# Twelve loads that keep one DMA stream full: half-size int32 loads from SyncE in place of converted ones from GpSimd

## The chip, the cores and the metric

The kernel runs on one core of one Trainium2 chip. The metric is the device time of one execution in microseconds. The kernel before was timed three times.

## The reference

The input x is a 1024 x 12500 matrix of int32 zeros and ones, W a 12500 x 16 matrix of float32. With m = (x > 0) as numbers:

```
s = m @ W                                  # 1024 x 16
q = m @ sum(W * W, axis=-1)                # 1024
y = 0.5 * (sum(s * s, axis=-1) - q)        # 1024
```

So x must be read once, 51.2 MB of it, and everything else is small.

## The kernel before

The host lays x out so that the 12500 fields lie across 128 partitions in 97 chunks of 128 fields, plus a remainder. A chunk is 1024 numbers of int32 on each partition. The 97 chunks are 76 main ones and a tail of 21. Batch entries are handled as 8 tiles of 128.

**Loads.** SyncE issues two loads of int32 at the very start, ahead of the block (L121): the first brings the weights, the remainder and 4 chunks, the second 8 chunks (`PLAIN_LOADS = [4, 8]`, both into `x_plain`). GpSimd waits for the first of them, then issues the remaining 64 main chunks as four loads of 16 chunks, which the DMA converts from int32 to bf16 on the way (L148). They go alternately into the two buffers `x_half0` and `x_half1`, each 16 x 1024 bf16 wide. Load b with b at 2 or above waits until the masks of load b-2 have been made, which frees its buffer. Between loads 1 and 2 GpSimd copies the weights (L143). Behind the last of the four it issues the tail, also converted: five loads (8, 6, 4, 2 and 1 chunks; L154) for 7 of the 8 batch tiles, into the space of `x_plain`, and four (L160) for the last tile into `x_last`.

**Weights.** VectorE makes the squares and sums (L171, L174) and splits each weight into three bf16 parts (L177 to L183), once the first load is there; it needs GpSimd's copy for the split.

**Masks and products.** VectorE turns x into bf16 masks with a compare (L186) and TensorE multiplies them with the weights (L266). The mask buffer `masks_all` has two slots of one pair of chunks each (`PAIR = 2`, `RING = 2`). For `x_plain` one instruction fills both slots (4 chunks) and so waits until TensorE has used both; for `x_half` one instruction fills one slot (2 chunks, 2048 columns) and waits for that slot alone (`mask_used`). TensorE does 16 products on a pair. `mask_ready` counts pairs made. The wait of VectorE on a half load stands in a hardware loop over `TURNS` and, inside, over the pairs of the buffer.

**End.** After the tail's last pair VectorE sums seven tiles, then the short masks of the last tile (`mask_last`) and their products follow, the last sums are taken (L236 to L259), and SyncE stores y (L135).

Of the kernel before, what the change touches and what calls it, by code (L numbers as in the profile page):

```python
# [10 lines left out]
BF16 = mybir.dt.bfloat16  # L11
I32 = mybir.dt.int32

P = 128
BATCH = 1024
# [21 lines left out]

PLAIN_LOADS = [4, 8]
PLAIN = sum(PLAIN_LOADS)
HALF = 16  # L40
TURNS = 2

PAIR = 2
RING = 2
# [1 line left out]
PLAIN_PAIRS = PLAIN // PAIR  # L46
HALF_PAIRS = HALF // PAIR
PAIRS = MAIN // PAIR
# [9 lines left out]
def build(nc: bass.Bass, x: bass.AP, out: bass.AP):  # L58

    FACTORS = 16  # L60
# [4 lines left out]
    X_AT = LEFT_AT + LEFT  # L65
    assert x.shape[1] == X_AT + CHUNKS * BATCH
    assert MAIN == PLAIN + 2 * TURNS * HALF and all(k % QUAD == 0 for k in PLAIN_LOADS + [HALF])
    assert PAIRS % RING == TRUNK_PAIRS % RING == 0
    assert sum(TRUNK_LOADS) == sum(LAST_LOADS) == TRUNK_PAIRS * PAIR + 1 == TAIL

    with ExitStack() as ctx:
        def sb(name, shape, dt):
            return ctx.enter_context(nc.sbuf_tensor(name, shape, dt))

        def sem(name):
            return ctx.enter_context(nc.semaphore(name))

        x_plain = sb("x_plain", [P, X_AT + PLAIN * BATCH], I32)
        x_half = [sb(f"x_half{h}", [P, HALF * BATCH], BF16) for h in range(2)]

        masks_all = sb("masks_all", [P, LEFT + QUAD * BATCH], BF16)
        masks = masks_all[:, LEFT:LEFT + QUAD * BATCH].rearrange("p (s c) -> p s c", s=RING)
        w = x_plain[:, W_AT:LEFT_AT].bitcast(F32).rearrange("p (c f) -> p c f", f=FACTORS)
# [6 lines left out]
        wq = sb("wq", [P, ALL_CHUNKS, COLS], F32)  # L90
# [8 lines left out]
        plain_loaded = [sem(f"plain_loaded{n}") for n in range(len(PLAIN_LOADS))]  # L99
        half_loaded = [sem(f"half_loaded{h}") for h in range(2)]  # L100
# [3 lines left out]
        prep_done = sem("prep_done")  # L104
        mask_ready = sem("mask_ready")
# [24 lines left out]
        with nc.Block() as block:  # L130

            @block.sync
            def _(sp):
                sp.wait_ge(close_done, CLOSE_STEPS)
                sp.dma_start(out, y[:, :]).then_inc(out_stored, 16)  # L135

            @block.gpsimd
            def _(pool):

                pool.wait_ge(plain_loaded[0], 16)  # L140
                for b in range(2 * TURNS):
                    if b == 2:
                        nc.gpsimd.tensor_copy(wq[:, :, 0:FACTORS], w).then_inc(prep_done, 1)  # L143
                    if b >= 2:

                        pool.wait_ge(mask_ready, PLAIN_PAIRS + (b - 1) * HALF_PAIRS)
                    at = X_AT + (PLAIN + b * HALF) * BATCH
                    pool.dma_start(x_half[b % 2][:, :], x[:, at:at + HALF * BATCH]).then_inc(half_loaded[b % 2], 16)  # L148


                c = 0
                for n, k in enumerate(TRUNK_LOADS):
                    at = X_AT + MAIN * BATCH + c * TRUNK
                    pool.dma_start(x_trunk[:, c * TRUNK:(c + k) * TRUNK],  # L154
                                   x[:, at:at + k * TRUNK]).then_inc(trunk_loaded[n], 16)
                    c += k
                c = 0
                for n, k in enumerate(LAST_LOADS):
                    at = X_AT + MAIN * BATCH + TAIL * TRUNK + c * P
                    pool.dma_start(x_last[:, c * P:(c + k) * P], x[:, at:at + k * P]).then_inc(last_loaded[n], 16)  # L160
                    c += k

            @block.vector
            def _(dve):
# [32 lines left out]

                with dve.Fori(0, TURNS, 1) as turn:
                    for h in range(2):
# [149 lines left out]
```

## Time and profile before

| | |
|---|---|
| median of 3 runs | 127.4 us (127.38 to 127.41) |
| the profiled execution | 127.51 us |
| its span, first to last instruction | 126.2 us |
| DMA packets' time, share of 16 engines' span | 97.6% (83.3% GpSimd's queue, 14.3% SyncE's) |
| read from HBM | 52.06 MB, 413 GB/s over the span |
| VectorE busy | 49.2 us (39%) |
| TensorE busy | 39.4 us (31%) |

Queue q0 holds what GpSimd issues, q1 what SyncE issues. The sizes of issues and the GB/s count bytes written: for a converted load they are half of the bytes read. In windows, a packet's whole time is booked in the window in which it starts, so short windows give shares above 1 or of 0. PE is TensorE, DVE is VectorE, POOL is GpSimd, SP is SyncE; a q behind the name is that engine's queue of instructions that aren't counted as busy. L12 is line 12 of the kernel.

### The profile page before, as it was taken

How to read it: one execution, taken by the hardware profiler on the slowest of the kernel's cores; microseconds unless marked ns; L12 is line 12 of the kernel's file. 1: busy time of each engine (PE TensorE's matmuls, PEld its weight loads, DVE VectorE, ACT ScalarE, POOL GpSimd, SP SyncE). 2: the span in 40 equal slices, each digit the busy share in tenths (PEclk: the TensorE clock that was granted, in tenths of full speed). 3: DMA queues.
4: the chain of work that ended last, by engine and by line, in shares of the span. 5: the costliest groups of instructions: out<-in, count | busy, mean ns of one | idle time of the engine just before them, and what ended most of it. 6: DMA issues, size and time to landing. Idle time of an engine off the chain costs nothing.

```text
span 126.2 us, 2054 instructions
## 1 busy us (share of the span) xinstructions
PE 39.4 (31%) x812; PEld 35.2 (28%) x812; DVE 49.2 (39%) x60; POOL 8.9 (7%) x18
## 2 busy tenths in 40 slices
PE   0000000150045971000783000684000594447553
PEld 0000000040044861000773000574000483446441
DVE  0005999800646670001680000762000665423553
POOL 0005400000000001000008800000000000000000
PEclk9999999999999998555555555555555559555555
DMA  4999995998977997997797799799779998999990
GB/s 131 425 491 436 395 332 166 332 291 208 332 166 166 280 218 166 197 301 166 166 332 166 166 301 197 166 208 291 166 166 239 218 218 185 218 215 208 208 198 5
DMA packets 2304, 29.78 MB, mean 236 GB/s; under 512 B 512, under 2 KB 896, under 8 KB 1280
## 3 DMA queue, kind: packets, MB, share of 16 engines
q0 software_dynamic: 1872, 22.28, 83.3%
q1 hardware_dynamic: 432, 7.50, 14.3%
HBM read 52.06 MB, written 0.00 MB: 413 GB/s over the span
## 4 chain that ended last, share of the span: by engine, by line
DMA 84%; DVE 5%; PE 5%; POOL 2%; issue 2%; another core or an unknown queue 1%; DVEq 0%
DMA x_plain<-x_dram 47%; DMA x_half<-x_dram 38%; PE acc L266 5%; DVE masks_all L186 3%; POOL x_half L148 1%; DVE mask_last L186 1%; POOL x_plain L154 1%; DVE sums L236 1%; DVE sums L246 0%; DVE halves L259 0%; DVEq L186 0%; DVEq L204 0%; DVEq L223 0%; DVEq L130 0%
## 5 line engine op out<-in xcount | busy, mean ns | idle before, releaser
L266 PE MATMUL acc<-wq_parts,masks_all 128*128 (+2 forms) x791 | 37.9, 219 | 83.3 <-DVE masks_all L186 83.0
L266 PEld LDWEIGHTS acc<-wq_parts,masks_all 128*128 128x128 bf16 (+2 forms) x791 | 34.2, 118 | 86.9 <-issue 86.7
L186 DVE TENSOR_SCALAR masks_all<-x_half 128x2048 bf16 x32 | 21.9, 694 | 44.3 <-DMA x_half<-x_dram 37.1
L186 DVE TENSOR_SCALAR masks_all<-x_plain 128x1792 bf16<-128x1792 bf16 (+4 forms) x11 | 13.3, 1217 | 17.6 <-DMA x_plain<-x_dram 12.9
L148 POOL DMA_DIRECT2D x_half<-x_dram x4 | 2.3, 566 | 62.8 <-DVE masks_all L186 52.3
L171 DVE SCALAR_TENSOR_TENSOR w_sq<-x_plain 128x1584 f32<-128x1584 f32 x1 | 1.8, 1808 | 10.7 <-DMA x_plain<-x_dram 10.7
L154 POOL DMA_DIRECT2D x_plain<-x_dram x5 | 2.7, 556 | 0.0
L160 POOL DMA_DIRECT2D x_last<-x_dram x4 | 2.2, 592 | 0.0
L183 DVE TENSOR_TENSOR wq_parts<-wq_rest,wq_parts 128x1683 bf16<-128x1683 f32 x1 | 1.9, 1917 | 0.0
L179 DVE TENSOR_TENSOR wq_rest<-wq,wq_parts 128x1683 f32<-128x1683 f32 x1 | 1.9, 1911 | 0.0
L266 PE MATMUL acc<-wq_parts,mask_last 128*128 128x51 bf16 x21 | 1.5, 222 | 1.5 <-DVE mask_last L186 1.3
L177 DVE CAST wq_parts<-wq 128x1683 bf16<-128x1683 f32 x1 | 1.9, 1910 | 0.0
L181 DVE CAST wq_parts<-wq_rest 128x1683 bf16<-128x1683 f32 x1 | 1.9, 1906 | 0.0
L174 DVE TENSOR_REDUCE wq<-w_sq 128x99 f32<-128x1584 f32 x1 | 1.8, 1804 | 0.0
L143 POOL COPY wq<-x_plain 128x1584 f32<-128x1584 f32 x1 | 1.7, 1722 | 0.0
L266 PEld LDWEIGHTS acc<-wq_parts,mask_last 128*128 128x128 bf16 x21 | 1.0, 118 | 1.9 <-DVE mask_last L186 1.9
L186 DVE TENSOR_SCALAR mask_last<-x_last 128x1280 bf16<-128x1280 bf16 (+3 forms) x4 | 1.2, 332 | 0.6 <-DMA x_last<-x_dram 0.6
L236 DVE TENSOR_REDUCE sums<-acc 128x119 f32<-128x357 f32 (+1 forms) x2 | 0.7, 370 | 0.8 <-PE acc L266 0.8
L225 DVE MEMSET masks_all<- 128x256 uint32 x1 | 0.3, 272 | 1.3 <-DMA x_plain<-x_dram 1.3
L246 DVE SCALAR_TENSOR_TENSOR sums<-sums 128x112 f32<-128x112 f32 x1 | 0.3, 275 | 0.0
L252 DVE TENSOR_REDUCE y<-sums 128x7 f32<-128x119 f32 x1 | 0.3, 271 | 0.0
L259 DVE CUSTOM_DVE_ANT_0 halves<-sums 128x16 f32<-128x16 f32 x1 | 0.2, 235 | 0.0
(5 smaller groups left out, 0.5 us busy)
## 6 DMA issues: line engine op xcount, KB each, us to landing
x_half<-x_dram POOLq DMA_DIRECT2D x4, 4096.0 KB, 31.2
x_plain<-x_dram SPq DMA_DIRECT2D x1, 4096.0 KB, 31.3
x_plain<-x_dram SPq DMA_DIRECT2D x1, 3224.0 KB, 10.0
x_plain<-x_dram POOLq DMA_DIRECT2D x1, 1792.0 KB, 39.1
x_plain<-x_dram POOLq DMA_DIRECT2D x1, 1344.0 KB, 45.0
x_plain<-x_dram POOLq DMA_DIRECT2D x1, 896.0 KB, 48.8
x_plain<-x_dram POOLq DMA_DIRECT2D x1, 448.0 KB, 50.4
x_last<-x_dram POOLq DMA_DIRECT2D x1, 320.0 KB, 52.0
```

The source lines that it names most:

```text
L148: pool.dma_start(x_half[b % 2][:, :], x[:, at:at + HALF * BATCH]).then_inc(half_loaded[b % 2], 16)
L154: pool.dma_start(x_trunk[:, c * TRUNK:(c + k) * TRUNK], x[:, at:at + k * TRUNK]).then_inc(trunk_loaded[n], 16)
L160: pool.dma_start(x_last[:, c * P:(c + k) * P], x[:, at:at + k * P]).then_inc(last_loaded[n], 16)
L171: nc.vector.scalar_tensor_tensor(out=w_sq[:, :, :], in0=w, scalar=-0.5, in1=w, op0=ALU.mult, op1=ALU.mult).then_inc(sq_done, 1)
L174: nc.vector.tensor_reduce(wq[:, :, FACTORS], w_sq[:, :, :], AX_X, ALU.add).then_inc(prep_done, 1)
L177: nc.vector.tensor_copy(part(0), wq[:, :, :]).then_inc(prep_done, 1)
L179: nc.vector.tensor_tensor(wq_rest[:, :, :], wq[:, :, :], part(0), ALU.subtract).then_inc(prep_done, 1)
L181: nc.vector.tensor_copy(part(1), wq_rest[:, :, :]).then_inc(prep_done, 1)
L183: nc.vector.tensor_tensor(part(2), wq_rest[:, :, :], part(1), ALU.subtract).then_inc(prep_done, 1)
L186: return nc.vector.tensor_scalar(dst, src, 0.0, None, ALU.is_gt)
L236: return nc.vector.tensor_reduce(sums[:, j:j + k, :], acc[:, j:j + k, 0:PARTS * COLS].rearrange("p j (t f) -> p j f t", t=PARTS), AX_X, AL ...
L266: return nc.tensor.matmul(acc[:, j, 0:PARTS * COLS], mask, weights, start=start, stop=stop, skip_group_check=True)
```

## The change

The 64 chunks between the first twelve and the tail are no longer converted. They come in eight loads of 8 chunks as int32, issued by SyncE; the two buffers keep their bytes (8 x 1024 int32 in place of 16 x 1024 bf16). GpSimd copies the weights as soon as the first load is there, then waits until the masks of the seventh of the eight loads have been made, and issues the tail. The mask instruction for a pair now reads int32; its code and that of TensorE is otherwise unchanged, as the loops follow from `HALF` and `TURNS`.

```diff
-HALF = 16
-TURNS = 2
+HALF = 8
+TURNS = 4
...
-        x_half = [sb(f"x_half{h}", [P, HALF * BATCH], BF16) for h in range(2)]
+        x_half = [sb(f"x_half{h}", [P, HALF * BATCH], I32) for h in range(2)]
...
             @block.sync
             def _(sp):
+                for b in range(2 * TURNS):
+                    if b >= 2:
+                        sp.wait_ge(mask_ready, PLAIN_PAIRS + (b - 1) * HALF_PAIRS)
+                    at = X_AT + (PLAIN + b * HALF) * BATCH
+                    sp.dma_start(x_half[b % 2][:, :], x[:, at:at + HALF * BATCH]).then_inc(half_loaded[b % 2], 16)
                 sp.wait_ge(close_done, CLOSE_STEPS)
...
             @block.gpsimd
             def _(pool):
                 pool.wait_ge(plain_loaded[0], 16)
-                for b in range(2 * TURNS):
-                    if b == 2:
-                        nc.gpsimd.tensor_copy(wq[:, :, 0:FACTORS], w).then_inc(prep_done, 1)
-                    if b >= 2:
-                        pool.wait_ge(mask_ready, PLAIN_PAIRS + (b - 1) * HALF_PAIRS)
-                    at = X_AT + (PLAIN + b * HALF) * BATCH
-                    pool.dma_start(x_half[b % 2][:, :], x[:, at:at + HALF * BATCH]).then_inc(half_loaded[b % 2], 16)
+                nc.gpsimd.tensor_copy(wq[:, :, 0:FACTORS], w).then_inc(prep_done, 1)
+                pool.wait_ge(mask_ready, PLAIN_PAIRS + (2 * TURNS - 1) * HALF_PAIRS)
```

## Rows read from the trace of the kernel before

**Rows 1.** The page: DMA over 40 slices, its queues, and HBM bytes.
```profile
DMA  4999995998977997997797799799779998999990
...
q0 software_dynamic: 1872, 22.28, 83.3%
q1 hardware_dynamic: 432, 7.50, 14.3%
HBM read 52.06 MB, written 0.00 MB: 413 GB/s over the span
```

**Rows 2.** The chain of waits in order of time: start us, us, what.
```profile
0.74 9.97 DMA x_plain<-x_dram
...
11.01 0.66 POOL x_half L148
11.67 47.46 DMA x_half<-x_dram
59.13 0.03 issue
...
60.15 0.14 issue
60.29 0.89 PE acc L266 x16
...
65.73 0.71 DVE masks_all L186
66.44 0.28 issue
66.72 0.53 POOL x_half L148
...
68.28 48.77 DMA x_plain<-x_dram
```

**Rows 3.** Windows: length, busy of PE, PEld, DVE, POOL, PEclk, DMA share, GB/s.
```profile
1.00:1.70 0.70, 0.00 (x0) 0.00 (x0) 0.00 (x0) 0.00 (x0) 1.00 0.00 0
1.70:2.00 0.30, 0.00 (x0) 0.00 (x0) 0.00 (x0) 0.00 (x0) 1.00 3.86 946
...
2.60:10.20 7.60, 0.00 (x0) 0.00 (x0) 0.00 (x0) 0.00 (x0) 1.00 0.99 427
...
13.00:14.00 1.00, 0.00 (x0) 0.00 (x0) 1.00 (x1) 0.91 (x1) 1.00 1.21 524
14.00:14.80 0.80, 0.00 (x0) 0.00 (x0) 0.77 (x2) 0.00 (x0) 1.00 0.00 0
14.80:15.20 0.40, 0.00 (x0) 0.00 (x0) 0.40 (x1) 0.00 (x0) 1.00 5.13 1311
```

**Rows 4.** Timeline, first part: start us, us, instruction, [idle before, releaser].
```profile
10.74 1.81 DVE L171 SCALAR_TENSOR_TENSOR w_sq<-x_plain 128x1584 f32<-128x1584 f32 x1 [10.74 <-DMA x_plain<-x_dram]
...
12.19 1.72 POOL L143 COPY wq<-x_plain 128x1584 f32<-128x1584 f32 x1
12.58 1.80 DVE L174 TENSOR_REDUCE wq<-w_sq 128x99 f32<-128x1584 f32 x1
...
22.08 2.69 DVE L186 TENSOR_SCALAR masks_all<-x_plain 128x4864 bf16<-128x4864 int32 x1
...
24.91 2.08 PE L266 MATMUL acc<-wq_parts,masks_all 64*128 64x51 bf16 x48 [24.91 <-DVE masks_all L186]
32.53 2.29 DVE L186 TENSOR_SCALAR masks_all<-x_plain 128x4096 bf16<-128x4096 int32 x1 [7.77 <-DMA x_plain<-x_dram]
...
36.68 2.29 DVE L186 TENSOR_SCALAR masks_all<-x_plain 128x4096 bf16<-128x4096 int32 x1 [1.85 <-PE acc L266]
...
40.15 1.38 DVE L186 TENSOR_SCALAR masks_all<-x_half 128x2048 bf16 x2 [1.18 <-PE acc L266]
```

**Rows 5.** Timeline, two later landings of 16-chunk loads and the first of the tail.
```profile
59.45 1.30 DVE L186 TENSOR_SCALAR masks_all<-x_half 128x2048 bf16 x2 [12.30 <-DMA x_half<-x_dram]
...
78.93 1.29 DVE L186 TENSOR_SCALAR masks_all<-x_half 128x2048 bf16 x2 [12.50 <-DMA x_half<-x_dram]
...
98.21 1.30 DVE L186 TENSOR_SCALAR masks_all<-x_half 128x2048 bf16 x2 [12.29 <-DMA x_half<-x_dram]
...
106.48 0.27 DVE L225 MEMSET masks_all<- 128x256 uint32 x1 [1.29 <-DMA x_plain<-x_dram]
```

**Rows 6.** Groups by line and shape: x, busy us, mean ns, idle before.
```profile
L186 DVE TENSOR_SCALAR masks_all<-x_half 128x2048 bf16 x32 | 21.9, 694 | 44.3 <-DMA x_half<-x_dram 37.1 <-PE acc L266 7.2
L186 DVE TENSOR_SCALAR masks_all<-x_plain 128x4096 bf16<-128x4096 int32 x2 | 4.6, 2294 | 9.6 <-DMA x_plain<-x_dram 7.8 <-PE acc L266 1.9
...
L186 DVE TENSOR_SCALAR masks_all<-x_plain 128x4864 bf16<-128x4864 int32 x1 | 2.7, 2686 | 0.0
...
L177 DVE CAST wq_parts<-wq 128x1683 bf16<-128x1683 f32 x1 | 1.9, 1910 | 0.0
```

**Rows 7.** DMA issues: KB written each, us from issue to landing.
```profile
x_plain<-x_dram SPq DMA_DIRECT2D x1, 4096.0 KB, 31.3
x_plain<-x_dram SPq DMA_DIRECT2D x1, 3224.0 KB, 10.0
...
out_dram<-y SPq DMA_DIRECT2D x1, 4.0 KB, 1.4
```

## The prediction

> **What bounds the kernel now.** I read the page first. Its slices show DMA at 0.7 to 0.9 from the second to the last but one, and the two queues' packets fill 83.3% + 14.3% = 97.6% of sixteen engines' span [rows 1]. VectorE and TensorE are far from full. The chain of waits says the same: after the start it is two long pieces of DMA, 47.46 us and 48.77 us, with about 8 us of VectorE, TensorE and GpSimd between them that only shows who issued the next load [rows 2]. So one question decides: does the stream of packets stay without holes, and does it run at the same rate?
>
> For the rate I read windows and the distance of landings. Two 16-chunk converted loads land 78.93 - 59.45 = 19.48 us and 98.21 - 78.93 = 19.28 us apart [rows 5]. 16 chunks are 16 x 128 x 1024 x 4 = 8.39 MB read, so that is 431 to 435 GB/s, and 9.7 us for 8 chunks. SyncE's int32 loads, alone in the queue from 2.6 to 10.2 us, run at 427 GB/s, where bytes written and read are the same [rows 3]. The rate goes by bytes read, converted or not.
>
> **The change, part by part.**
>
> *Rate of the 64 chunks.* 8 loads x 9.7 us in place of 4 x 19.4 us: 0. Bounds: 427 against 433 GB/s on 33.6 MB is +1.1 us; from the shares of the queues, q0 moves 44.56 MB read in 83.3% and q1 7.50 MB in 14.3% [rows 1], 0.535 against 0.524 MB per percent, but q1 carries the start-up. I take 0, as the window begins in the middle of packets.
>
> *Masks.* A pair of 2048 columns costs 694 ns from bf16. From int32, 4096 columns cost 2294 ns and 4864 cost 2686 ns [rows 6], 0.51 ns a column above some 205 ns, so 2048 columns cost about 1.25 us. 32 pairs x 0.556 us = 17.8 us more of VectorE, 67 us in all, still under the span. The nearest slower row is the CAST at 1910 ns for 1683 columns [rows 6], which would make it 2.3 us; the same instruction on int32 is the nearer row, so I take 1.25. A slot's loop is mask 1.25 + 0.14 + 16 products 0.89 + 0.14 = 2.42 us [rows 2], a little under two masks, 2.50 us, so VectorE sets the pace: 4 pairs in 5.05 us. That is beside a load of 9.7 us. It is hidden everywhere but where the next load waits for it.
>
> *Buffers.* This is the part that costs. Each holds 8 chunks now, 9.7 us of stream, not 19.4. SyncE queues both `x_plain` loads and the first two half loads at once; q1 works them off in order, as the first `x_plain` load landed 10.0 us after its issue although the second was issued right behind it [rows 7]. With the first landing at 0.74 + 9.97 = 10.71 [rows 2], the next three land at about 20.4, 30.1 and 39.8 us. The stream then ends unless half load 2 is already queued, and that waits for the masks of half load 0. When are they made?
>
> - VectorE is busy with the weights until 22.08 as before, then the first mask ends at 24.77, and TensorE's 48 products end at 24.91 + 2.08 = 26.99 [rows 4]. 0.13 later, at 27.12, the second quad starts; it no longer waits for data, which were late before (7.77 us of idle time ahead of 32.53).
> - Quads follow at 36.68 - 32.53 = 4.15 us, and from the last quad to the first pair of a half load it takes 40.15 - 36.68 = 3.47 us [rows 4]. So the third quad starts at 31.27 and the first pair at 34.74.
> - Four pairs later, at 39.8, the masks of half load 0 are ready, just as half load 1 lands. SyncE issues half load 2 at 39.9.
>
> How long does a load take to come when nothing is queued? The first load took 9.97 us from issue for 3224 KB, 3.30 MB, which at 430 GB/s is 7.7 us: 2.3 us of start-up, which the landing of a queued load doesn't pay. So the stream loses 39.9 + 2.3 - 39.8 = 2.4 us. From below: y's store of 4 KB lands after 1.4 us [rows 7], which gives 1.5 us; the first packets start about 1 us after the issue [rows 3]. From above: masks 0.5 us later by loop steps, 2.9 us. I take 2.3, since the same kind of load on the same queue is the nearest row, less a little for a start-up that may be coldest at the very beginning. Before, GpSimd had its loads 0 and 1 queued at 12 us and load 2 at 47.4, with load 1 in flight until 59.13: no hole.
>
> The Trainium skill (DMA: Bandwidth & Descriptors, Latency and other measured facts) puts the first byte of a load from SyncE at about 600 ns, against 1 us for one from GpSimd; the trace shows 1 us or more for the former. By an estimate from that page the hole would be some 0.4 us shorter, and the time 129.5 us.
>
> *Later reloads.* From half load b's landing: 0.32 us until the mask starts (59.13 to 59.45, [rows 2, 5]), 5.05 of masks, 0.1 to the issue, 2.3 of start-up, 7.8 us in all, against 9.7 of the load in flight. Slack 1.9 us at each of the five: cost 0. The hole doesn't come back.
>
> *GpSimd.* Its weight copy moves from 12.19 to about 10.9, beside L171 in place of L174. L174 with the copy wholly beside it costs 1.80 us, as L171 does, so 0; if the two did fight, at most 1.7 us, which would delay the masks and widen the hole by as much. The weights' split needs L174 and not the copy, so nothing is gained. The tail's nine issues wait for the masks of half load 6. With that load landing at X, the masks end at X + 5.4, the issue is 0.28 later [rows 2], and GpSimd's first packets come about 3.8 us behind an issue: issued at 11.01, no long packet until 14.8, while the stream went on in short ones (sixteen of 1.21 us at 13 to 14, [rows 2, 3]). So tail packets start at X + 9.5, and half load 7 ends at about X + 9.3 to 9.7. Cost 0 to 0.5, or 1.0 if GpSimd is slow; I take 0.2. It is queued with VectorE idle. Behind that wait only the tail is queued.
>
> *The end.* Half load 7's masks end about 5.4 us after its landing, and the tail's first load (8 chunks for 7 of 8 tiles) takes 8.5 us: hidden. From there the chain is as before, shifted.
>
> Sum: 2.3 + 0.2 = 2.5 us. The profiled execution took 127.51 us, which is 0.1 above the median, so 130.0 there and 129.9 against the runs.
>
> **The rivals.**
>
> - *No hole* (0.07). The masks of load 0 would have to be ready some 2.3 us sooner, or the start-up be hidden in the DMA's own queue. The trace speaks against it: VectorE's weights, 11.4 us in a row, were never waiting for anything. Time 127.4.
> - *Holes at every reload* (0.05). If the int32 mask of a pair cost above 1.25 + 1.9/4 = 1.7 us, the slack would be gone; at 2.3 us a pair, four take 9.3 us, the first hole is 4.2 us larger, and each two of the later reloads lose 2.4 us (a buffer's own round is then 0.3 + 9.3 + 0.1 + 2.3 + 9.7 = 21.7 us against 19.4), some 6 us: about 140 us. Against it stand the three int32 rows.
> - *A hole ahead of the tail* (0.10). GpSimd's late wait makes the tail's packets 1 us or more late, on top of the forecast: 131 to 132 us. For it speaks how close the two times are.
> - *Faster, by a rate of q1 that is higher once the descriptors come from hardware* (0.04). It decides from 3% on: the 64 chunks take 77.5 us, so 3% gives back the 2.3 us. 6% would give 125.2. The row at 427 GB/s speaks against it. The Trainium skill (the same page and section) has a rule for it: GpSimd's descriptor rings lie in SBUF and are its best guess why two of the DMA engines are slower; SyncE's loads have no ring there. By that rule the change would gain; the trace has no sign of it in the totals.
>
> **How the numbers follow.** The forecast as worked out has 0.74. Its own range is 1.5 - 0 to 2.9 + 0.5: 128.9 to 130.8. The range for 8 in 10 takes some of the hole ahead of the tail: 128.7 to 131.0. What a measurement here can tell from no change is about 0.2%, 0.25 us. Slower by more than that: 0.74 + 0.05 + 0.10; same 0.07; faster 0.04.
>
> **What would show it.** In the profile after: DMA's slices show one dip at about 40 us and none before it; windows from 39.3 to 41.7 hold almost no packets; half load 2's first mask starts near 52.3; the int32 pairs of 2048 columns cost 1.25 us; the gaps between the later landings are 9.7 us; the first mask of the tail comes 2 to 3 us after 106.48 [rows 5]. Wrong would make it: landings of int32 loads at another distance than 9.7 us, masks of load 0 ready well before 39 us, or SyncE's loads being worked off in parallel so that the second `x_plain` load lands late and the whole mask chain with it.

## The result, and the profile after

The changed kernel takes 130.06 us (median of 6 runs, 129.99 to 130.41) against 127.41 us of the kernel before beside it (127.38 to 127.54): a ratio of 1.0211, 95% interval 1.0200 to 1.0223, 2.65 us slower. 129.9 had been forecast, with 128.7 to 131.0 as the range. Of the kernels below, only that with loads of 4 chunks in two buffers had executions in a slower state (150.5 and 150.8 us, the first of them the profiled one, against 146.0 and 147.7), and its ratio is that of the two faster ones.

The page of the changed kernel, answering to [rows 1]:

```profile
DMA  4999899799895999899899899899899999999990
...
HBM read 52.06 MB, written 0.00 MB: 405 GB/s over the span
```

As many bytes are read, at 405 in place of 413 GB/s over a span of 128.7 us. The slices are too coarse to show where the rest went. Windows show it (columns as in [rows 3]):

```profile
39.00:39.50 0.50, 0.50 (x13) 0.41 (x10) 0.50 (x1) 0.00 (x0) 1.00 0.02 0
39.50:40.50 1.00, 0.73 (x18) 0.69 (x16) 0.36 (x2) 0.00 (x0) 1.00 0.00 0
40.50:41.20 0.70, 0.19 (x5) 0.05 (x2) 0.70 (x1) 0.00 (x0) 1.00 2.41 655
41.20:42.00 0.80, 0.31 (x8) 0.32 (x9) 0.80 (x2) 0.00 (x0) 1.00 0.19 82
```

Between 39.0 and 40.5 us no data packet starts on any of the sixteen engines (the last ones of half load 1 have ended by 39.5). Then fourteen start within 0.7 us (655 GB/s x 0.7 us = 459 KB, fourteen of 32 KB), and the other two behind 41.2. The fourteen have 2.41 x 0.7 us x 16 = 27 us of packet time, some 1.9 us each, where a packet of 32 KB takes 1.2 in the steady stream. So the hole has two parts: a stretch without packets, and a first round in which each takes longer. The changed kernel has ten loads of x from SyncE, two plain and eight half, and the stream that they make is full but for this place. What bounds it stands in the chain (start us, us, what):

```profile
38.45 1.23 DVE masks_all L186
39.70 12.14 DMA x_half<-x_dram
```

The fourth mask of half load 0 ends at 39.7; half load 2, issued then, lands 12.14 us later, of which a queued load needs only the last 9.7. The timeline around it (start us, us, instruction, [idle before, releaser]), answering to [rows 4, 5]:

```profile
10.89 1.81 DVE L171 SCALAR_TENSOR_TENSOR w_sq<-x_plain 128x1584 f32<-128x1584 f32 x1 [10.89 <-DMA x_plain<-x_dram]
...
14.57 1.91 DVE L177 CAST wq_parts<-wq 128x1683 bf16<-128x1683 f32 x1
...
27.29 2.29 DVE L186 TENSOR_SCALAR masks_all<-x_plain 128x4096 bf16<-128x4096 int32 x1 [2.37 <-PE acc L266]
31.44 2.29 DVE L186 TENSOR_SCALAR masks_all<-x_plain 128x4096 bf16<-128x4096 int32 x1 [1.85 <-PE acc L266]
34.91 4.76 DVE L186 TENSOR_SCALAR masks_all<-x_half 128x2048 bf16 x4 [1.18 <-PE acc L266]
40.31 4.76 DVE L186 TENSOR_SCALAR masks_all<-x_half 128x2048 bf16 x4 [0.64 <-DMA x_half<-x_dram]
52.16 4.76 DVE L186 TENSOR_SCALAR masks_all<-x_half 128x2048 bf16 x4 [7.08 <-DMA x_half<-x_dram]
61.87 4.76 DVE L186 TENSOR_SCALAR masks_all<-x_half 128x2048 bf16 x4 [4.95 <-DMA x_half<-x_dram]
...
91.01 4.76 DVE L186 TENSOR_SCALAR masks_all<-x_half 128x2048 bf16 x4 [4.97 <-DMA x_half<-x_dram]
101.62 4.76 DVE L186 TENSOR_SCALAR masks_all<-x_half 128x2048 bf16 x4 [5.85 <-DMA x_half<-x_dram]
108.96 0.27 DVE L225 MEMSET masks_all<- 128x256 uint32 x1 [2.57 <-DMA x_plain<-x_dram]
```

Read it from the top. The quads start at 27.29 and 31.44, right behind TensorE, no longer behind a landing. Half load 0 is masked from 34.91 to 39.67. Half load 1 lands just after, 0.3 us ahead of its first mask at 40.31, and nothing is queued behind it. Half load 2's first mask is at 52.16, 11.85 us after that of half load 1; from there on they come 9.71 us apart. The hole is 11.85 - 9.7 = 2.15 us. The tail's first work starts at 108.96, 2.48 us after the 106.48 of before [rows 5], and everything behind it is shifted by as much: y's store is issued at 127.22, before at 124.75.

GpSimd's part in the same profile, and the windows in which its tail loads take over from half load 7:

```profile
10.92 3.15 POOL L147 COPY wq<-x_plain 128x1584 f32<-128x1584 f32 x1 [10.47 <-DMA x_plain<-x_dram]
96.08 2.79 POOL L154 DMA_DIRECT2D x_plain<-x_dram  x5 [82.02 <-DVE masks_all L186]
```
```profile
98.80:99.40 0.60, 0.00 (x0) 0.00 (x0) 0.00 (x0) 0.60 (x3) 1.00 0.00 0
99.40:100.00 0.60, 0.00 (x0) 0.00 (x0) 0.00 (x0) 0.60 (x2) 1.00 1.85 382
```

The tail is issued at 96.08. Its first data packet starts at 99.43, and sixteen of 14 KB have started by 100.0 (382 GB/s x 0.6 us = 229 KB). On each engine that is the moment in which the last data packet of half load 7 ends, so the stream has no hole here.

The mask of a pair, all 32 of them (answering to [rows 6]), against 694 ns before:

```profile
L186 DVE TENSOR_SCALAR masks_all<-x_half 128x2048 bf16 x32 | 37.8, 1224 | 34.8 <-DMA x_half<-x_dram 33.4 <-PE acc L266 1.2
```

### The profile page after: what moved, and what is told of

Same layout as the page of the kernel before. It is cut to its first block, busy times and chain, and to the rows that moved or that the text cites. A ratio compares the mean times of both kernels' runs of the same rounds, so it can differ in the third digit from the quotient of the medians.

```text
span 128.7 us, 2068 instructions
## 1 busy us (share of the span) xinstructions
PE 43.0 (33%) x812; PEld 36.9 (29%) x812; DVE 65.1 (51%) x60; POOL 8.3 (6%) x14
## 4 chain that ended last, share of the span: by engine, by line
DMA 60%; DVE 23%; PE 7%; issue 4%; POOL 3%; DVEq 2%
DMA x_half<-x_dram 32%; DMA x_last<-x_dram 20%; DVE masks_all L186 13%; DMA x_plain<-x_dram 8%; PE acc L266 7%; POOL x_plain L154 2%; DVE wq_rest L179 1%; DVE wq_parts L177 1%; DVE wq_parts L181 1%; DVE wq_parts L183 1%; DVE w_sq L171 1%; DVE wq L174 1%; POOL x_last L160 1%; DVEq L204 1%; DVEq L200 0%
## 5 line engine op out<-in xcount | busy, mean ns | idle before, releaser
L266 PE MATMUL acc<-wq_parts,masks_all 128*128 (+2 forms) x791 | 41.6, 222 | 82.1 <-DVE masks_all L186 82.0
L266 PEld LDWEIGHTS acc<-wq_parts,masks_all 128*128 128x128 bf16 (+2 forms) x791 | 35.9, 120 | 87.7 <-issue 87.5
L186 DVE TENSOR_SCALAR masks_all<-x_half 128x2048 bf16 x32 | 37.8, 1224 | 34.8 <-DMA x_half<-x_dram 33.4
L171 DVE SCALAR_TENSOR_TENSOR w_sq<-x_plain 128x1584 f32<-128x1584 f32 x1 | 1.8, 1809 | 10.9 <-DMA x_plain<-x_dram 10.9
L147 POOL COPY wq<-x_plain 128x1584 f32<-128x1584 f32 x1 | 3.1, 3145 | 10.5 <-DMA x_plain<-x_dram 10.5
L177 DVE CAST wq_parts<-wq 128x1683 bf16<-128x1683 f32 x1 | 1.9, 1908 | 0.0
L174 DVE TENSOR_REDUCE wq<-w_sq 128x99 f32<-128x1584 f32 x1 | 1.8, 1804 | 0.0
```

The costliest lines, as they stand in the source:

```text
L171: nc.vector.scalar_tensor_tensor(out=w_sq[:, :, :], in0=w, scalar=-0.5, in1=w, op0=ALU.mult, op1=ALU.mult).then_inc(sq_done, 1)
L174: nc.vector.tensor_reduce(wq[:, :, FACTORS], w_sq[:, :, :], AX_X, ALU.add).then_inc(prep_done, 1)
L177: nc.vector.tensor_copy(part(0), wq[:, :, :]).then_inc(prep_done, 1)
L186: return nc.vector.tensor_scalar(dst, src, 0.0, None, ALU.is_gt)
L266: return nc.tensor.matmul(acc[:, j, 0:PARTS * COLS], mask, weights, start=start, stop=stop, skip_group_check=True)
```

## The experiments

All ratios are to the kernel before, run on the same chip beside them. For each kernel the same three readings are made: A, the end of the masks of half load 0; B, the first mask of half load 1, 0.3 us behind its landing; C, the first mask of half load 2. The hole is C - B - 9.7. The lead is B - 0.3 - A: how long before the last queued load's landing the masks are ready that the next load waits for.

**Masks of the second x_plain load by pairs.**

```diff
-                for k in range(RING, PLAIN_PAIRS, RING):
+                for k in range(RING, PLAIN_PAIRS):
                     a = X_AT + k * PAIR * BATCH
                     dve.wait_ge(plain_loaded[1], 16)
-                    dve.wait_ge(mask_used, k)
-                    make_mask(masks_all[:, LEFT:LEFT + QUAD * BATCH],
-                              x_plain[:, a:a + QUAD * BATCH]).then_inc(mask_ready, RING)
+                    dve.wait_ge(mask_used, k - RING + 1)
+                    make_mask(masks[:, k % RING, :], x_plain[:, a:a + PAIR * BATCH]).then_inc(mask_ready, 1)
```

> The changed kernel, but the two masks of four chunks from the second x_plain load are made as four masks of one pair. Theory (the loss is one hole of about 2.15 us, since half load 2 waits for the masks of half load 0 and these are ready only as the stream runs out): those masks are ready near 36.5 us in place of 39.7, half load 2 is queued before the stream ends, the hole closes, time 127.9 us (127.5 to 128.2). Rival (the loss lies in the rate of the int32 loads or ahead of the tail): no change, 130.1 us.

127.88 us against 127.52, ratio 1.0031 (1.0020 to 1.0043). VectorE's timeline:

```profile
26.38 4.72 DVE L186 TENSOR_SCALAR masks_all<-x_plain 128x2048 bf16<-128x2048 int32 x4 [1.65 <-PE acc L265]
31.14 4.76 DVE L186 TENSOR_SCALAR masks_all<-x_half 128x2048 bf16 x4
40.14 4.76 DVE L186 TENSOR_SCALAR masks_all<-x_half 128x2048 bf16 x4 [4.24 <-DMA x_half<-x_dram]
49.86 4.76 DVE L186 TENSOR_SCALAR masks_all<-x_half 128x2048 bf16 x4 [4.96 <-DMA x_half<-x_dram]
```

Four masks of a pair run without a break (26.38 to 31.10), where two quads each waited for TensorE. A = 35.90, B = 40.14, C = 49.86: the lead is 3.94 us, the hole 0.02. Of the 2.65 us, 2.3 are gone with one part of VectorE's schedule changed, and the loads, their size, type and engine left as they are.

**The same for the last four of those chunks.** The first four of them stay one quad.

> As the run before it, but only the last four of these chunks are masked by pairs. Theory: masks of half load 0 ready near 38.1 us, 1.6 us sooner, the hole shrinks from 2.15 to about 0.55 us, time 128.5 us. Rival: 130.1 us.

129.01 us, ratio 1.0119 (1.0101 to 1.0137): between the two, and 0.5 us above the forecast.

```profile
33.05 4.76 DVE L186 TENSOR_SCALAR masks_all<-x_half 128x2048 bf16 x4
40.31 4.76 DVE L186 TENSOR_SCALAR masks_all<-x_half 128x2048 bf16 x4 [2.51 <-DMA x_half<-x_dram]
50.51 4.76 DVE L186 TENSOR_SCALAR masks_all<-x_half 128x2048 bf16 x4 [5.44 <-DMA x_half<-x_dram]
```

A = 37.81, B = 40.31, C = 50.51: lead 2.2, hole 0.50, as expected. This hole has no stretch without packets to speak of. The first sixteen of half load 2 follow right behind the last of half load 1, but they take longer:

```profile
39.00:39.80 0.80, 0.00 (x0) 0.00 (x0) 0.00 (x0) 0.00 (x0) 1.00 1.95 655
```

That is 1.95 x 0.8 us = 1.56 us each in place of 1.21. The other 0.5 us appears only at the tail, whose first work is 107.96 - 89.34 = 18.62 us behind half load 6's first mask; in the changed kernel it is 108.96 - 91.01 = 17.95. A landing needs all sixteen engines, and here they have drifted apart: they start a packet within 0.40 us of each other ahead of the hole (37.89 to 38.29), within 0.87 behind it (41.72 to 42.59) and still within 0.86 at 93.78, where the changed kernel has 0.50. That fits the late landing, but no run tests it.

**One more cast among the weights, in the changed kernel and in the one before.**

```diff
+        spare = sb("spare", [P, ALL_CHUNKS, COLS], BF16)
...
                 dve.wait_ge(prep_done, 4)
+                nc.vector.tensor_copy(spare[:, :, :], wq_rest[:, :, :])
                 nc.vector.tensor_copy(part(1), wq_rest[:, :, :]).then_inc(prep_done, 1)
```

> The changed kernel with one more CAST of 128x1683 (1.91 us) on VectorE among the weights, into a spare tile. Theory: VectorE's chain up to the masks of half load 0 sets the reload, so the hole grows by 1.9 us, time 132.0 us. Rival (loss elsewhere): VectorE is busy 51% of the span, the cast is hidden, 130.1 us.

> The kernel before with the same extra CAST. Theory: VectorE had 7.8 us idle ahead of the second x_plain load, so nothing moves, 127.4 us. Rival (any VectorE time among the weights counts): 129.3 us.

In the changed kernel 131.18 us, ratio 1.0288 (1.0273 to 1.0303), 3.66 us above the kernel before beside it, 1.01 more than the change; in the one before 127.53, ratio 1.0000 (0.9991 to 1.0010). The size is off because the cast is cheaper than its like:

```profile
18.54 1.04 DVE L182 CAST spare<-wq_rest 128x1683 bf16<-128x1683 f32 x1
19.50 1.90 DVE L183 CAST wq_parts<-wq_rest 128x1683 bf16<-128x1683 f32 x1
...
35.93 9.56 DVE L188 TENSOR_SCALAR masks_all<-x_half 128x2048 bf16 x8 [1.18 <-PE acc L268]
53.26 4.76 DVE L188 TENSOR_SCALAR masks_all<-x_half 128x2048 bf16 x4 [7.77 <-DMA x_half<-x_dram]
```

Into the spare tile, where its columns lie side by side, it takes 1.04 us; into `wq_parts`, where each 17 stand 51 apart, 1.90. So the masks move by 35.93 - 34.91 = 1.02 us, and C by 1.10. A = 35.93 + 9.56 / 2 = 40.71 is now behind half load 1's landing; with that landing at about 40.1 (40.0 in the change, and this execution's first landing is 0.1 later) the lead is -0.6 us and the hole 3.2. VectorE is busy half of the span, and still each us that it is later here is a us of the kernel. The same cast before costs nothing.

**The size alone:** eight converted loads of 8 chunks, issued by GpSimd.

```diff
-HALF = 16
-TURNS = 2
+HALF = 8
+TURNS = 4
```

> The kernel before with HALF 8 and TURNS 4 alone: eight converted loads of 8 chunks, still issued by GpSimd, bf16 buffers of half the bytes. Theory (the size of the buffer in chunks makes the hole; engine and type do not): the second x_plain load shares the stream with half loads 0 and 1 and lands at 32.5 us, the masks of half load 0 are ready near 43.4, GpSimd's next packets come at 47.5, while the stream ran out at 39.5: a hole of 8 us, time 135.4 us (134 to 137), worse than the change. Rival (int32 or SyncE is what costs): 127.4 us.

128.93 us against 127.57, ratio 1.0108 (1.0086 to 1.0130). The sign is that of the theory, the size is not: 1.36 us in place of 8.

```profile
27.14 2.29 DVE L186 TENSOR_SCALAR masks_all<-x_plain 128x4096 bf16<-128x4096 int32 x1 [2.37 <-PE acc L266]
...
36.61 1.39 DVE L186 TENSOR_SCALAR masks_all<-x_half 128x2048 bf16 x2 [0.48 <-PE acc L266]
...
38.30 0.53 POOL L148 DMA_DIRECT2D x_half<-x_dram  x1 [24.39 <-DVE masks_all L186]
40.05 1.29 DVE L186 TENSOR_SCALAR masks_all<-x_half 128x2048 bf16 x2 [2.04 <-DMA x_half<-x_dram]
...
51.11 1.29 DVE L186 TENSOR_SCALAR masks_all<-x_half 128x2048 bf16 x2 [8.20 <-DMA x_half<-x_dram]
```

Two steps of the expectation failed. The second `x_plain` load was there before 27.14 (that mask waited for TensorE), and not at 32.5. It took 25.2 us from its issue, and 31.3 in the kernel before [rows 7]:

```profile
x_plain<-x_dram SPq DMA_DIRECT2D x1, 4096.0 KB, 25.2
```

With converted loads of 8 chunks, a packet writes 16 KB and reads 32, like one of SyncE's, and not 64 as before. From 14.85 us on the two queues' packets alternate on each engine, all of 1.23 us, so SyncE's load gets half of the stream and not a third. And GpSimd's packets came soon:

```profile
39.00:39.50 0.50, 0.02 (x1) 0.00 (x0) 0.00 (x0) 0.00 (x0) 1.00 0.04 0
39.50:40.00 0.50, 0.00 (x0) 0.00 (x0) 0.00 (x0) 0.00 (x0) 1.00 3.00 393
```

The issue is at 38.30, and twelve packets start between 39.5 and 40.0 (393 GB/s x 0.5 us = 197 KB, twelve of 16 KB), 1.2 to 1.7 us behind it. The 3.8 us that the prediction read from GpSimd's first issue, beside SyncE's stream, don't hold where nothing else is queued. A = 38.00, B = 40.05, C = 51.11: lead 1.75, hole 1.36, the whole of the difference. So the size of the loads alone makes the kernel slower, by half of what the change does.

**Size and type, the engine kept:** as the last, with int32 buffers.

> The kernel before with HALF 8, TURNS 4 and int32 buffers, all loads still issued by GpSimd: the size-only kernel plus the type. Theory (hole = a start-up less the lead, the lead being the time from the masks of half load 0 to the landing of half load 1): the int32 masks take 4.76 us in place of 3.25, so they are ready at 39.5 in place of 38.0 and the hole grows by 1.5 us over the size-only kernel's 1.36, to 2.8 or 2.9 us; time 130.4 us (130.1 to 130.7), a little above the change, as GpSimd's start-up (3.0 us from the masks) is longer than SyncE's (2.5). Rival (the type costs nothing beyond the size): 128.9 us.

130.30 us against 127.45, ratio 1.0235 (1.0218 to 1.0252), as the theory has it.

```profile
34.73 4.76 DVE L186 TENSOR_SCALAR masks_all<-x_half 128x2048 bf16 x4 [1.18 <-PE acc L266]
40.15 4.76 DVE L186 TENSOR_SCALAR masks_all<-x_half 128x2048 bf16 x4 [0.66 <-DMA x_half<-x_dram]
52.37 4.76 DVE L186 TENSOR_SCALAR masks_all<-x_half 128x2048 bf16 x4 [7.46 <-DMA x_half<-x_dram]
```

A = 39.49, B = 40.15, C = 52.37: lead 0.36, hole 2.52. The int32 masks (4.76 us for four in place of 1.38 + 0.48 + 1.39 = 3.25) bring the other half. Moving the issue to SyncE then makes 2.85 us of excess into 2.65, but the two intervals overlap (1.0218 to 1.0252 and 1.0200 to 1.0223), so a gain by it is not shown.

The holes beside their leads:

| kernel | lead us | hole us | sum us | excess over before us |
|---|---|---|---|---|
| by pairs | 3.94 | 0.02 | | 0.36 |
| half by pairs | 2.2 | 0.50 | 2.7 | 1.49 |
| the change | 0.34 | 2.15 | 2.5 | 2.65 |
| extra cast | -0.6 | 3.2 | 2.6 | 3.66 |
| size alone, GpSimd | 1.75 | 1.36 | 3.1 | 1.36 |
| size and type, GpSimd | 0.36 | 2.52 | 2.9 | 2.85 |

For these loads of 8 chunks, a reload by SyncE must be free to go some 2.6 us before the last queued load lands, one by GpSimd some 3.0; what is missing is lost nearly one to one: 2.8 us less of lead (2.2 to -0.6) makes 2.7 us more of hole. How well one hole repeats is seen in two kernels further down whose loads and masks up to there are those of a row of the table. With the copy of the weights later, which repeats the change, a lead of 0.34 goes with a hole of 2.31, not 2.15; with the tail sooner, which repeats the kernel by pairs, a lead of 3.93 goes with 0.27, not 0.02. So a hole scatters by up to 0.25 us, and the step from 2.6 to 3.0 is not much more than that.

**Three buffers.** Half load 2 goes into the space of the second `x_plain` load, and each later one waits for the masks three loads back; VectorE's loop is unrolled.

```diff
+        third = X_AT + PLAIN_LOADS[0] * BATCH
+        bufs = [x_half[0][:, :], x_half[1][:, :], x_plain[:, third:third + HALF * BATCH]]
...
-                        sp.wait_ge(mask_ready, PLAIN_PAIRS + (b - 1) * HALF_PAIRS)
+                        sp.wait_ge(mask_ready, PLAIN_PAIRS + (b - 2) * HALF_PAIRS)
...
-                    sp.dma_start(x_half[b % 2][:, :], x[:, at:at + HALF * BATCH]).then_inc(half_loaded[b % 2], 16)
+                    sp.dma_start(bufs[b % 3], x[:, at:at + HALF * BATCH]).then_inc(half_loaded[b % 3], 16)
```

> The changed kernel with a third buffer of 8 chunks, in the space of the second x_plain load, which is free near 33.7 us; half load 2 goes there, and each later load waits for the masks three loads back. VectorE's loop over loads is unrolled. Theory: no hole, time 127.6 us (127.3 to 128.0). Rival (int32 loads run slower, or the tail's wait costs): 129 us or more.

128.01 us against 127.57, ratio 1.0033 (1.0023 to 1.0044), at the upper end of the forecast.

```profile
40.00 4.65 DVE L188 TENSOR_SCALAR masks_all<-x_half 128x2048 bf16<-128x2048 int32 x4 [0.51 <-DMA x_half<-x_dram]
49.72 4.65 DVE L188 TENSOR_SCALAR masks_all<-x_plain 128x2048 bf16<-128x2048 int32 x4 [5.07 <-DMA x_plain<-x_dram]
```

Half load 1 and 2 are 9.72 us apart: no hole, with VectorE's schedule untouched. Two different cures leave the same 0.36 to 0.44 us over the kernel before.

**Loads of 4 chunks in two buffers** (HALF 4, TURNS 8).

> The changed kernel with HALF 4 and TURNS 8: sixteen int32 loads of 4 chunks. Theory, with the prices of the prediction (start-up of a load into an idle queue 2.3 us, 0.3 us to the first mask): the stream runs out at 30.2 us less half a us, the masks of half load 0 are ready at 37.3, the first hole is 9.5 us; then a buffer's own round is 0.3 + 2.5 + 0.1 + 2.3 + 4.85 = 10.1 us against 9.7 for two loads, 0.4 us for each two loads, 2.8 us in all: about 139.9 us (137 to 142). Rival (each load has a fixed price of its own, 2.5 us over eight loads): 132.6 us.

Ratio 1.151 (1.1453 to 1.1567), some 147 us: far above both. The profiled execution took 150.47 us. The chain:

```profile
37.17 7.16 DMA x_half<-x_dram
...
46.84 8.80 DMA x_half<-x_dram
...
58.16 9.71 DMA x_half<-x_dram
```

The first reload is as the theory had it: issued into an idle queue at 37.17, it lands after 7.16 us, 4.85 of stream and 2.3 of start-up. The later ones in the chain, issued while the other buffer's load is still in flight, land after 8.8 to 9.8 us, where 7.2 had been counted. At 46.84 the load in flight has 2.4 us left, and the new one lands 6.4 us behind it, 1.5 more than the 4.9 of a steady stream; at 58.16 it has 2.8 us left, and the new one lands 7.0 us behind it, 2.1 more. So a load behind another that is about to end pays for the rest of that one and then much of a start-up; the sum had taken only the longer of the two. It also means that the 2.6 us above are no rule for loads of 4 chunks: here leads of 2.4 to 2.8 us still lost 1.5 to 2.1. Why, the runs don't show.

**The same bytes in four buffers of 4 chunks.** Loads of 4 chunks, each waiting for the masks four loads back, and the tail behind the masks of the last load but two.

> The changed kernel with the same bytes of buffer cut into four of 4 chunks, sixteen int32 loads, each waiting for the masks four loads back; the tail is issued after the masks of the last load but two. Theory (hole = 2.5 us less the lead): the first reload waits for 4 chunks of masks, ready at 37.3, and the stream lands its end at 40.0: a lead of 2.7 us, no hole, time 127.9 us (127.6 to 128.3). Rival (small loads have a price of their own, as the two-buffer kernel with loads of 4 chunks took 7 us more than its waits explained): each of twelve reloads costs some 0.5 us, 133 to 134 us.

> As the run before it, with the second x_plain load masked by pairs too, so that the first reload has 3.2 us more of lead. Theory: nothing is left to win, the same time as the run before it within 0.2 us. Rival (the lead that a small load needs is above 2.5 us): faster than the run before it by more than 0.2 us.

128.56 us against 127.43, ratio 1.0097 (1.0080 to 1.0115), 0.3 us above its range; with the second `x_plain` load masked by pairs too 128.62, ratio 1.0086 (1.0072 to 1.0100), the same, as forecast. The lead is what was missing in the two-buffer kernel, not the size of the loads: 147 us becomes 128.6, and the 3.5 us more of lead that the pairs bring change nothing. Without the pairs the first reload is issued at 37.16, 2.9 us ahead of the landing before it at 40.04, and lands at 45.21: 5.17 us behind it, 0.3 lost, and not 1.5 to 2.1 as with two buffers.

```profile
50.14 2.36 DVE L186 TENSOR_SCALAR masks_all<-x_half 128x2048 bf16<-128x2048 int32 x2 [2.54 <-DMA x_half<-x_dram]
...
94.19 2.37 DVE L186 TENSOR_SCALAR masks_all<-x_half 128x2048 bf16<-128x2048 int32 x2 [2.54 <-DMA x_half<-x_dram]
```

Nine loads from 50.14 to 94.19 are 4.894 us each, 9.79 for 8 chunks against 9.71 in the change: 0.04 us for each load more, 0.6 us for sixteen of them, most of what this kernel lies above that with three buffers. It is not the only thing between them. GpSimd waits for the same pair ahead of the tail, but the masks of a load of 4 chunks are made sooner, so the tail is issued at 91.96 and its packets take turns with the last load's: that one's first mask comes 10.05 us behind the one before it (104.24 - 94.19), not 4.9.

**The copy of the weights beside L174 again.**

```diff
                 pool.wait_ge(plain_loaded[0], 16)
+                pool.wait_ge(sq_done, 1)
                 nc.gpsimd.tensor_copy(wq[:, :, 0:FACTORS], w).then_inc(prep_done, 1)
```

> The changed kernel with GpSimd's weight copy waiting for the end of L171, so that it lies beside L174 as before. The copy took 3.15 us beside L171 in the changed kernel and 1.72 us before. If L171, with its two tensor inputs, is what slows the copy: about 1.75 us again, ending near 14.5 us, and the time is unchanged within 0.3 us of 130.1. Rival (the copy is slow for another reason, its being the first after the landing or the loads in flight): 3.1 us, ending near 15.9 us, which delays the split of the weights and the reload by 1.3 us, 131.4 us.

```profile
12.72 1.50 POOL L148 COPY wq<-x_plain 128x1584 f32<-128x1584 f32 x1 [12.28 <-DVE w_sq L172]
```

1.50 us, and the time is 129.98 us in a single run. The run moves the copy away from L171 and from the landing at once; the overlaps tell the two apart. In the kernel before the copy lay beside L171 for the 0.36 us from 12.19 to 12.55 [rows 4] and took 0.22 us more than here; in the changed kernel it lay beside it for 1.78 us, from 10.92 to 12.70, and took 1.65 more. In both, some 1.37 us of the copy are left when L171 ends. So the copy as good as stands still while L171 runs. VectorE lost nothing by it (L171 took 1.81 us in each case).

The same run shows half load 7 undelayed, 9.71 us behind half load 6 (91.05), with the tail's first work at 108.94 as in the changed kernel:

```profile
100.76 4.84 DVE L187 TENSOR_SCALAR masks_all<-x_half 128x2048 bf16 x4 [4.95 <-DMA x_half<-x_dram]
```

**The tail sooner,** in the kernel by pairs: GpSimd waits for the masks of half load 5 and not 6.

```diff
-                pool.wait_ge(mask_ready, PLAIN_PAIRS + (2 * TURNS - 1) * HALF_PAIRS)
+                pool.wait_ge(mask_ready, PLAIN_PAIRS + (2 * TURNS - 2) * HALF_PAIRS)
```

> The kernel with the second x_plain load masked by pairs, which had no hole left and took 127.88 us against 127.52, and the tail issued one load sooner (after the masks of half load 5). Theory (what is left, 0.35 us, is the slightly longer distance of the int32 landings, 9.71 against 9.69 us, and a start that varies, not the tail's wait): unchanged, 127.8 us (127.7 to 128.0). Rival (the tail's late issue costs the 0.35 us): 127.5 us.

131.34 us against 127.45, ratio 1.0322 (1.0296 to 1.0348). Neither theory nor rival had this: 3.5 us slower than without the edit.

```profile
89.18 4.83 DVE L186 TENSOR_SCALAR masks_all<-x_half 128x2048 bf16 x4 [4.96 <-DMA x_half<-x_dram]
107.28 4.76 DVE L186 TENSOR_SCALAR masks_all<-x_half 128x2048 bf16 x4 [13.27 <-DMA x_half<-x_dram]
113.25 0.27 DVE L224 MEMSET masks_all<- 128x256 uint32 x1 [1.22 <-PE acc L265]
...
116.30 1.09 DVE L186 TENSOR_SCALAR masks_all<-x_plain 128x3584 bf16<-128x3584 bf16 x1 [1.82 <-PE acc L265]
```

Half load 7's first mask comes 18.1 us behind that of half load 6, not 10.7 as without the edit: from 88.88 us on the tail's packets take turns with its own. The tail's data are there early and are of no use, as the masks are made in order; from 113.25 on VectorE waits for TensorE and no longer for data (1.82 us of idle time ahead of the second quad), and the end is set by masks and products. The wait for load 6 that the change put ahead of the tail is therefore not a cost against going a whole load sooner; it protects the last load. Steps smaller than a load were not tried.

## Why the prediction was right, and where it missed

**The hole** was the mechanism, at the place and for the reason given: masks of half load 0 forecast for 39.8 and ready at 39.67, half load 2's first mask forecast near 52.3 and seen at 52.16, a hole of 2.3 and then 2.15 us. Two cures that share nothing but the lead, a dose of lead in either direction, and the extra cast that costs 1.0 us here and nothing before show it.

**The term for the tail,** 0.2 us, was not paid. The prediction had the tail's packets start about 3.8 us behind the issue, close to the end of half load 7, and it was so: issued at 96.08, first packet at 99.43, 3.35 us later, as half load 7's data end. In the other kernels that issue the tail beside SyncE's stream it took 3.0 to 4.4 us (1.4 in the one with loads of 4 chunks in two buffers); a load issued into a dry stream, in the size-alone kernel, had its first packet after 1.2. So the 3.8 us are not a fixed start-up of GpSimd's, and here they leave no hole. What sets them beside a full stream isn't shown. Half load 7's first mask does come 10.61 us behind that of load 6 instead of 9.71. Its data packets are not held up; on one of the sixteen engines a packet of the tail, 1.08 us long, goes ahead of the 4-byte packet that closes half load 7 (it starts at 100.93, the others by 99.94). That 0.9 us is hidden, as forecast: the mask of the tail waits 2.6 us for its data after it, and with the copy later, where half load 7 came 9.71 us behind load 6, the tail's first work was at 108.94 and not sooner.

**The rate** was put at 0. The int32 loads land 9.71 us apart, (91.01 - 52.16) / 4, where 16 converted chunks took 19.28 to 19.48, 9.69 for 8 [rows 5]. Those two distances differ by more than that, but the two kernels with loads of 8 chunks by GpSimd tell more: five loads are (99.55 - 51.11) / 5 = 9.688 us apart converted and (100.98 - 52.37) / 5 = 9.722 us as int32. That is 0.03 us a load, some 0.2 to 0.3 us over eight, and it is what the second of them keeps above its hole (2.85 - 2.52); the first keeps nothing (1.36 - 1.36).

**The sum.** The tail's first work moved by 2.48 us: 2.15 of hole, 0.15 as the first landing came at 10.86 in place of 10.71, and some 0.2 of rate. The 0.15 belongs to this execution; the first landing lies anywhere from 10.68 to 10.95 us in the traces here. So the hole was forecast for the right reason, but that the sum of 2.5 met 2.65 so closely is partly luck: one term a little too large, one that wasn't there and one left out.

**The copy** was costed at 0 and is, but it took 3.15 us and not 1.72, as it stood still beside L171. The prediction looked for a fight on VectorE's side only, and took the copy before to lie wholly beside L174, though its first 0.36 us lay beside L171. It ended at 14.07, 0.5 us before L177 needed it.

**Masks:** 1.25 us forecast, 1.224 measured, four in 4.76 and not 5.05; hidden at every later reload, as forecast: with A' = 52.16 + 4.76 = 56.92 against a landing at 61.57, the lead is 4.65 us.

**The rivals.** No hole: refuted by the windows. Holes at every reload: not at 8 chunks, but that is what 4 chunks in two buffers have. A hole ahead of the tail: none. A faster rate for SyncE's loads: int32 loads land 9.71 us apart by SyncE and 9.72 by GpSimd, so no sign of it. The Trainium skill (DMA: Bandwidth & Descriptors, Latency and other measured facts) gives GpSimd's descriptor rings in SBUF as its best guess why two of the DMA engines are usually slower; in these two distances nothing of that shows. By the 600 ns to the first byte in the same section the hole would have been 0.4 us shorter than forecast, by the estimate in the prediction; it was 0.15 shorter, and the first packets behind it start 0.8 to 1.5 us after the issue at 39.70.

What stays open: some 0.1 to 0.2 of the 0.36 to 0.44 us that the kernels without a hole keep over the kernel before, the 0.5 us beyond the hole in the kernel half by pairs, and the price of a load queued behind one that is about to end. No version ran faster than the kernel before; the best of those without a hole is 0.3% behind it, at the same stream without holes.

## What to carry to other kernels

When DMA is the bound, ask of every load not how long it takes but how long before the last queued one lands it is free to go; here, with loads of 8 chunks, 2.6 us (SyncE) or 3.0 (GpSimd) of that lead were needed, and what was missing was lost nearly one to one, whatever the busy shares said. Half as much of x in a ring of two buffers halves the stream that covers the first consumer, and the first reload is the one to check, because start-up work (here the weights) is still ahead of the masks there. And don't queue late work beside the last load that is still needed: two queues take turns, and the urgent one then takes nearly twice its time (18.1 us for 9.7 here).

## What the hardware showed that was not expected

GpSimd's copy of 128x1584 f32 took 3.15 us when it began beside a VectorE instruction with two tensor inputs (L171), 1.72 us when only its first 0.36 us lay beside it, and 1.50 us beside a reduction (L174) alone; VectorE's own time was the same. The first packets of a reload that is issued late were slow even where no stretch without packets went before them: 1.56 us each for 1.21 at a lead of 2.2 us. A CAST of 128x1683 to bf16 took 1.04 us into side-by-side columns and 1.90 into groups of 17 that stand 51 apart. TensorE's granted clock was at the higher of its two levels, 2.4 GHz, throughout the profiles of the change and of the other kernels with int32 buffers, but for the one with the tail sooner (mean 0.992 of full). In the kernel before it fell to the lower, 1.2 GHz, between 49 and 50 us, some 2 us after TensorE had run out of masks at 47.86 and in an idle stretch of 12.4 us, and stayed there for most of the rest (mean 0.711); with the size alone the mean was 0.68. 16 products took 0.89 us at either level, so none of the times above hangs on it.
